# The query's chain one context block later on every engine, in a gated cross-attention and expert kernel

## The chip, the cores and the metric

The kernel runs on the 8 cores of one Trainium2 chip, 128 rows of the input on each core; all cores read the same context and the same weights and run the same program. The metric is the device time in microseconds (us) of the slowest core. Two runs of the kernel before are known, 302.12 and 308.94 us, and one profiled execution.

## The reference, cut to what matters

Two residual layers. The first attends from x (4 x 256 x 256) to a context of 4 x 1601 rows, taken together as 6404 keys; the second is a mixture of 64 experts with 8 chosen. Cut to the first layer, with its quantisations:

```python
q = (layernorm(x) @ Wq + bq).reshape(1, B * N, H, hd)           # 1024 rows, 16 heads of 16
kv = (cond @ Wkv + bkv).reshape(1, -1, 2, H, hd)                 # 6404 keys
q = _fq_sym(q * scale, axis=-1)                                  # rounded to 127 steps per row and head
k = _fq_sym(k, axis=-1)
v = _fq_sym(v, axis=2)                                           # one step per column, over all 6404 keys
attn = softmax(einsum('bhqd,bhkd->bhqk', q, k))
attn = _fq_unsigned(attn, axis=-1)                               # 255 steps
out = einsum('bhqk,bhkd->bhqd', attn, v) @ Wp + bp
x = x + tanh(g_xattn) * out
x = x + tanh(g_ffn) * ffn(layernorm(x))
```

## The kernel before, in words

The program is written by hand, engine by engine, with semaphores; nothing reorders it. It has three stages.

**The context stage** (to about 112 us) goes over 13 blocks of 512 keys (the last has 260). For block c TensorE projects the keys (`project_k`, into the PSUM tile pk), the values of block c-1 (`project_v`, into pv), and transposes three bf16 parts of the quantised keys of block c-1 (`turn_keys`, L790, into pt). Its loop variable c runs one ahead: pass c holds `project_k(c)`, `project_v(c-1)` and `turn_keys(c-1)`, in this order, except that pass 2 ends with `turn_keys(0)` and pass 3 has `turn_keys(1)` ahead of `project_v(2)`. Every projection is made of three matmuls (high by high, high by low, low by high), from a copy in reduced precision (`ctx_hi`, ScalarE L560) and its rest (`ctx_lo`, half of it on VectorE, L1056, and half on GpSimd, L454).

VectorE does for each block `quantise(c)`: L1094 the largest value of each head, L1095 and L1096 the step and its inverse, L1099 the rounded keys (kint, and with it pk may be overwritten: semaphore k_taken), L1104 the keys times their step (kq). Then `v_maxima` (L1109) and the next `split_low` (L1056). GpSimd makes from kq the two rests (L464 kr, L467 klo), then its own `split_low` (L454). ScalarE takes pv (L565), casts the next block (L560), takes pt (L574) and issues the stores of the keys. The queue of SP loads and copies.

`project_k(c)` waits until `quantise(c-1)` has passed L1099 and until both halves of `ctx_lo` of block c are there. pk has a single buffer, so TensorE and VectorE take turns on it. L1104 waits until the transposes of two blocks before are done.

**The query's chain** lies between these blocks. On VectorE pass 1 has `normalise_x` (L1071 to L1073) and, behind `split_low(3)`, `finish_h`: L107 to L110, four instructions on one value per partition, and L1078, which writes h (128x256). TensorE transposes h (L824) in pass 2, behind `project_v(1)` and ahead of `turn_keys(0)`; ScalarE takes it in pass 1 (L601); TensorE projects it in pass 3 (L812, four matmuls); VectorE adds the bias (L1142, L1143) in pass 4, makes the steps (L1145 to L1147) in pass 5, rounds (L1149, L1151) in pass 6; TensorE transposes qint in pass 7 (L829); ScalarE takes it (L609, L612) in pass 6 and issues three stores (L615); SP loads the result (L410) behind the copies of block 7. The largest values of the query's heads and, in most passes, those of the keys lie in the PSUM tile pq (`amax_near`), which the transposed qint also uses; in the pass that meets it, the keys' largest values lie in SBUF (`amax`).

**The attention stage** (about 112 to 245 us) goes over 16 heads, 7 pieces of scores each: TensorE scores, VectorE copies and maxima (L1174), ScalarE exponentials, GpSimd unpacking, TensorE the product with the values. It starts with a wait for the loaded query. **The expert stage** follows.

Of the kernel before, what the change touches and what calls it, by code (L numbers as in the profile page):

```python
# [29 lines left out]
NC = -(-NK // KC)  # L30
# [82 lines left out]
def program(nc, io):  # L113
    with ExitStack() as ctx:
# [104 lines left out]
        qmax, amax_near, vcol = pq[:, 0:H], pq[:, 3 * H:7 * H], pq[:, KC - KD:KC]  # L219
        amax_early = pq[:, D:D + 4 * H]  # L220
# [134 lines left out]
        def _(sp):  # L355
# [47 lines left out]
            for c in range(NC):  # L403
                near(c)
                if c >= NC - 2:
                    store(sp, c)
                if c == 7:
                    sp.wait_ge(q_stored, 16 * PARTS)
                    sp.wait_ge(made, 4)
                    sp.dma_start(qT[0:QR, :, :], qT_d.rearrange("g (h d) t n -> (d t) (g h) n", d=HD)).then_inc(q_loaded, 16)  # L410
# [143 lines left out]
        def _(act):  # L554
# [39 lines left out]
            for c in range(NC):  # L594
                if c == 2:
                    take_turned(1)
                    store(act, 1)
                take_v(c)
                if c == 1:
                    act.wait_ge(hT_turned, 1)  # L600
                    nc.scalar.copy(hT[:, :, :].rearrange("p k n -> p (k n)"), pq[:, 0:D]).then_inc(hT_ready, 1)  # L601
                if c + CTXS < NC:
                    split_high(c + CTXS)
                if c == 0:
                    act.wait_ge(qsteps, VAR1)
                    nc.scalar.activation(ln[:, 1:2], ln[:, 0:1], ACT.Sqrt).then_inc(root, 1)
                if c == 6:
                    act.wait_ge(q_turned, 1)
                    nc.scalar.copy(qturn[:, :, :].rearrange("p k n -> p (k n)"),  # L609
                                   pq[:, 0:P].bitcast(BF16)).then_inc(q_taken, 1)  # L610
                    act.wait_ge(made, 5)
                    nc.scalar.copy(q0[0:HD, :], pq[0:HD, 0:KC // 8].bitcast(BF16)).then_inc(q_taken, 1)  # L612
                    act.wait_ge(q_taken, 1)
                    for part in range(PARTS):
                        act.dma_start(qT_d[:, :, part, :].rearrange("g p n -> p g n"),  # L615
                                      qturn[:, :, :]).then_inc(q_stored, 16)
                if c == NC - 3:
                    act.wait_ge(ffn_in, 16 * 5)
                    nc.scalar.activation(tgates[:, :], gates[:, :], ACT.Tanh).then_inc(tanhs, 1)
                if 1 <= c < NC - 2:  # L620
                    take_turned(c if c > 1 else 0)
                    store(act, c if c > 1 else 0)
# [107 lines left out]
        def _(pe):  # L730
# [74 lines left out]
            for c in range(1, NC + 1):  # L805
                if c < NC:
                    project_k(c)
                if c == 3:
                    pe.wait_ge(hT_ready, 1)
                    pe.wait_ge(q_in, 32)  # L810
                    for k in range(KD):
                        mm = nc.tensor.matmul(pq[:, D:2 * D], hT[:, k, :], wq[:, k, :], start=(k == 0), stop=(k == KD - 1))  # L812
                    mm.then_inc(q_ready, 1)
                if c == 1:
                    pe.wait_ge(w_lo, 2)
                    pe.wait_ge(identb_ready, 1)
                if c == 3:
                    turn_keys(1)
                project_v(c - 1)
                if c == 2:  # L820
                    pe.wait_ge(ident_in, 16)
                    pe.wait_ge(h_ready, 1)
                    for k in range(KD):
                        mm = nc.tensor.transpose(pq[:, k * P:(k + 1) * P], h[:, k * P:(k + 1) * P], ident[:, :])  # L824
                    mm.then_inc(hT_turned, 1)
                if c == 7:
                    pe.wait_ge(qint_ready, 1)
                    for k in range(KD):
                        mm = nc.tensor.transpose(pq[:, 0:P].bitcast(BF16)[:, k * P:(k + 1) * P],  # L829
                                                 qint[:, k * P:(k + 1) * P], identb[:, :])  # L830
                    mm.then_inc(q_turned, 1)
                if 2 <= c < NC - 1:
                    turn_keys(c - 1 if c > 2 else 0)
# [211 lines left out]
        def _(dve):  # L1045
# [40 lines left out]
            def quantise(c):  # L1086

                n, b = tiles(c), c % 2
                peak = amax_early if c <= 1 else amax_near if 5 <= c < NC - 1 and c != 7 else amax
                if c == 8:  # L1090
                    dve.wait_ge(q_taken, 2)
                ph = heads(pk[:, 0:n, :])
                dve.wait_ge(k_ready, c + 1)
                kst.then(nc.vector.tensor_reduce(peak[:, 0:n * H], ph, AX.X, ALU.max, apply_absolute_value=True))  # L1094
                kst.then(nc.vector.tensor_scalar(kscale[:, 0:n * H], peak[:, 0:n * H], 1.0 / 127.0, QMIN, ALU.mult, ALU.max))  # L1095
                kst.then(nc.vector.reciprocal(kinv[:, 0:n * H], kscale[:, 0:n * H]))  # L1096
                if c == 1:
                    dve.wait_ge(k_first, 1)
                nc.vector.tensor_tensor(heads(kint[:, 0:n, :]), ph, last_axis(kinv[:, 0:n * H], HD),  # L1099
                                        ALU.mult).then_inc(k_taken, 1)  # L1100
                dve.wait_ge(k_taken, c + 1)
                if c >= 2:
                    dve.wait_ge(turned_ready, c - 1)
                nc.vector.tensor_tensor(heads(kq[:, b, 0:n, :]), heads(kint[:, 0:n, :]), last_axis(kscale[:, 0:n * H], HD),  # L1104
                                        ALU.mult).then_inc(kq_ready, 1)
# [24 lines left out]
            for c in range(NC):  # L1130
# [5 lines left out]
                if c == 1:  # L1136
                    normalise_x()
                    split_low(3)
                    finish_h()
                if c == 4:  # L1140
                    dve.wait_ge(q_ready, 1)
                    q.then(nc.vector.tensor_tensor(qf[:, :], qs, bq[:, :], ALU.add))  # L1142
                    q.then(nc.vector.tensor_reduce(qmax, qh, AX.X, ALU.max, apply_absolute_value=True))  # L1143
                if c == 5:
                    q.then(nc.vector.tensor_scalar(qscale[:, :], qmax, 1.0 / 127.0, 4 * QMIN, ALU.mult, ALU.max))  # L1145
                    q.then(nc.vector.reciprocal(qinv[:, :], qscale[:, :]))
                    q.then(nc.vector.tensor_scalar(sq[:, :], qmax, 0.25 / 127.0, QMIN, ALU.mult, ALU.max))  # L1147
                if c == 6:
                    q.then(nc.vector.tensor_tensor(qs.rearrange("p (h e) -> p h e", e=HD), qh, last_axis(qinv[:, :], HD),  # L1149
                                                   ALU.mult))  # L1150
                    nc.vector.tensor_scalar(qint[:, :], qs, ROUND, ROUND, ALU.add, ALU.subtract).then_inc(qint_ready, 1)  # L1151
# [150 lines left out]
```

## Time and profile before

| | us |
|---|---|
| two runs | 302.12, 308.94 (median 305.53) |
| profiled execution, its own time | 297.69 |
| span of its slowest core (core 7) | 295.9 |
| spans of all eight cores | 293.3 to 295.9 |
| busy on core 7: TensorE / VectorE / ScalarE / GpSimd | 266.5 / 255.8 / 211.9 / 210.8 |

A row of the trace gives the start and the duration of an instruction in us, its engine, line, operation, output and inputs, and in brackets how long the engine stood idle before it and what released it. PE is TensorE, DVE is VectorE, ACT is ScalarE, POOL is GpSimd; ACTq and SPq are instructions that issue transfers. Durations on POOL are rough.

### The profile page before, as it was taken

The page shows a single profiled execution, that of the slowest core. Times are in us where ns is not written, and L with a number is a line of the kernel's source. Part 1 is how long each engine was busy: PE and PEld are TensorE (multiplying, and loading weights), DVE is VectorE, ACT ScalarE, POOL GpSimd, SP SyncE. Part 2 cuts the span into 40 slices and gives each one's busy share as a digit, 9 for nine tenths or more (in the row PEclk, how much of TensorE's full clock was granted, in tenths as well). Part 3 has the DMA queues.
Part 4 walks back from the last instruction along what each step waited for, and adds up shares of the span by engine and source line. Part 5 has one row for each costly group of instructions (what it writes and reads, how often), then busy time and mean ns, then how long its engine had stood idle before and what let it go on. Part 6 is the DMA issues. An engine that isn't in the chain of part 4 may idle for free.

```text
span 295.9 us, 6420 instructions; the slowest of 8 cores (293.3 to 295.9 us)
## 1 busy us (share of the span) xinstructions
PE 266.5 (90%) x2581; PEld 204.5 (69%) x2581; DVE 255.8 (86%) x425; ACT 211.9 (72%) x203; POOL 210.8 (71%) x167
## 2 busy tenths in 40 slices
PE   6788799999999997987788888888888899999996
PEld 6676688888888885644455555555555698888885
DVE  5499799999899889999899999999999997786631
ACT  3652354444544359899989999999999897866631
POOL 8469574777677679889978888888888994342221
PEclk9999999999999999999899999999999999999999
DMA  5999744444575443597768774444400019997000
GB/s 157 265 346 302 138 115 113 106 110 106 125 135 116 108 109 94 64 164 161 155 155 190 192 188 84 83 84 88 81 11 2 0 27 255 316 350 258 1 1 18
DMA packets 22476, 39.73 MB, mean 134 GB/s; under 512 B 4205, under 2 KB 16958, under 8 KB 21822
## 3 DMA queue, kind: packets, MB, share of 16 engines
q1 hardware_dynamic: 14336, 32.02, 44.6%
q10 hardware_dynamic: 8110, 7.29, 9.3%
q8 instruction: 20, 0.33, 0.4%
q14 instruction: 10, 0.08, 0.1%
HBM read 29.17 MB, written 8.32 MB: 127 GB/s over the span
## 4 chain that ended last, share of the span: by engine, by line
PE 46%; DVE 40%; ACT 5%; POOL 3%; DMA 2%; issue 2%; SPq 1%; DVEq 0%; ACTq 0%
DVE s L1174 30%; PE pt L790 5%; PE pacc L1029 5%; ACT e L643 4%; PE pk L86 3%; PE pk L87 3%; PE pk L88 3%; PE pv L86 3%; PE pv L87 3%; PE pv L88 3%; PE pgu L86 3%; PE pgu L88 3%; DMA vT<-in_ctx 2%; PE pgu L87 2%; POOL pT L522 2%; PE po L913 2%
## 5 line engine op out<-in xcount | busy, mean ns | idle before, releaser
L1174 DVE TENSOR_SCALAR_CACHE_REDUCE s<-ps 128x1024 f32<-128x1024 f32 (+2 forms) x112 | 117.1, 1106 | 2.1 <-PE ps L868 1.9
L522 POOL TENSOR_SCALAR pT<-words 128x2048 bf16<-128x2048 uint8 (+1 forms) x56 | 87.3, 1577 | 8.9 <-ACT words L650 5.8
L643 ACT ACTIVATE e<-s,bias,sq 128x6404 uint8<-128x6404 f32 x15 | 86.0, 5731 | 1.1
L868 PE MATMUL ps<-kT,qT 128*128 128x512 bf16 (+2 forms) x208 | 62.8, 378 | 11.4 <-DVE s L1174 7.6
L565 ACT ACTIVATE vT<-pv,bv 128x512 f32<-128x512 f32 (+1 forms) x25 | 15.7, 677 | 40.2 <-PE pv L88 40.2
L464 POOL TENSOR_TENSOR kr<-kq 128x1024 f32<-128x1024 f32 (+1 forms) x13 | 24.7, 1899 | 26.0 <-DVE kq L1104 25.9
L86 PE MATMUL pk<-wkv_hi,ctx_hi 128*128 128x256 f32 x94 | 30.4, 324 | 5.2 <-DVE kint L1099 3.1
L868 PEld LDWEIGHTS ps<-kT,qT 128*128 128x128 bf16 x208 | 14.0, 98 | 28.7 <-DVE s L1174 25.1
L913 PEld LDWEIGHTS po<-v,pT 128*128 128x128 bf16 (+1 forms) x832 | 26.4, 96 | 9.3 <-POOL pT L522 6.1
L549 POOL TENSOR_TENSOR act_in<-gu,share 128x256 f32<-128x256 f32 (+1 forms) x17 | 11.6, 680 | 25.6 <-PE pat L1019 20.8
L896 PEld LDWEIGHTS pw<-ident,e 128*128 128x128 f32 x184 | 23.3, 144 | 9.2 <-issue 1.6
L913 PE MATMUL po<-v,pT 128*128 128x16 bf16 (+1 forms) x832 | 27.9, 170 | 1.6 <-POOL pT L522 0.9
L896 PE MATMUL pw<-ident,e 128*128 128x128 f32 x184 | 28.6, 279 | 0.0
L467 POOL TENSOR_TENSOR klo<-kr 128x1024 bf16<-128x1024 f32 (+1 forms) x13 | 27.3, 2098 | 1.0
L87 PE MATMUL pk<-wkv_lo,ctx_hi 128*128 128x256 f32 x94 | 26.5, 282 | 0.0
L88 PE MATMUL pk<-wkv_hi,ctx_lo 128*128 128x256 f32 x94 | 26.2, 278 | 0.0
L574 ACT COPY turned<-pt 128x1536 uint32<-128x1536 uint32 (+1 forms) x13 | 18.2, 1396 | 8.2 <-PE pt L790 6.7
L1214 DVE TENSOR_TENSOR w_lo<-w,w_hi 128x1024 fp32r<-128x1024 f32 x14 | 17.4, 1245 | 7.1 <-ACT w_hi L694 7.1
L86 PEld LDWEIGHTS pk<-wkv_hi,ctx_hi 128*128 128x128 f32 x94 | 18.2, 193 | 5.9 <-issue 5.9
L454 POOL TENSOR_TENSOR ctx_lo<-vT,ctx_hi 128x512 fp32r<-128x512 f32 (+2 forms) x13 | 17.0, 1305 | 5.3 <-ACT ctx_hi L560 5.3
L86 PE MATMUL pv<-ctx_hi,wkv_hi 128*128 128x512 f32 (+1 forms) x50 | 20.7, 414 | 0.1
L87 PE MATMUL pv<-ctx_lo,wkv_hi 128*128 128x512 f32 (+1 forms) x50 | 19.6, 392 | 0.0
(203 smaller groups left out, 630.4 us busy)
## 6 DMA issues: line engine op xcount, KB each, us to landing
w<-in_experts SPq DMA_DIRECT2D x16, 768.0 KB, 10.6
kT<-kT_parts SPq DMA_DIRECT2D x13, 600.4 KB, 6.5
vT<-in_ctx SPq DMA_DIRECT2D x11, 512.0 KB, 12.1
kT_parts<-turned ACTq DMA_DIRECT2D x11, 384.0 KB, 6.6
kT_parts<-turned ACTq DMA_DIRECT2D x11, 240.0 KB, 4.3
kT<-turned SPq DMA_DIRECT2D x36, 48.0 KB, 3.8
wkv<-in_Wkv SPq DMA_DIRECT2D x2, 256.0 KB, 6.1
vT<-in_ctx SPq DMA_DIRECT2D x2, 256.0 KB, 4.9
```

The lines of the kernel that those rows point to most:

```text
L86: nc.tensor.matmul(out, a_hi, b_hi, start=start, stop=False)
L87: nc.tensor.matmul(out, a_hi, b_lo, start=False, stop=False)
L88: return nc.tensor.matmul(out, a_lo, b_hi, start=False, stop=stop)
L464: pool.tensor_tensor(flat(kr1[:, b])[:, 0:n], flat(kq[:, b])[:, 0:n], split_view(kq, b)[:, 0:n], ALU.subtract).then_inc(rest_ready, 1)
L467: pool.tensor_tensor(klo[b][:, :, :].rearrange("p i d -> p (i d)")[:, 0:n], flat(kr1[:, b])[:, 0:n], split_view(kr1, b)[:, 0:n], ALU.subtr ...
L522: nc.gpsimd.tensor_scalar(*unpacking(u % 2, g), 1.0, 0.0, ALU.mult, ALU.add).then_inc(unpacked, 1)
L574: nc.scalar.copy(turned[:, c % 2].bitcast(U32)[:, :, :, 0:w], pt[:, :, :, :].bitcast(U32)[:, :, :, 0:w]).then_inc(turned_taken, 1)
L643: nc.scalar.activation(e8[:, u % 2, :], s[:, u % 2, :], ACT.Exp, bias=bias[:, u % 2:u % 2 + 1], scale=sq[:, u:u + 1], accum_out=sums[:, u: ...
L868: mm = nc.tensor.matmul(ps[:, piece_buffer(u, c), b - a:b - a + m], qT[:, u, :], kT[:, u % NEAR, b:b + m], start=True, stop=True)
L896: mm = nc.tensor.transpose(out[0:m, (t % 4) * P:(t % 4 + 1) * P], ew[:, t * P:t * P + m], ident[:, :])
L913: mm = nc.tensor.matmul(po[:, u * HD:(u + 1) * HD], pT[0:m, u % 2, t, :], v[0:m, u, t, :], start=(t == 16 * order[0]), stop=(t == min(16 * ...
L1174: nc.vector.tensor_scalar(s[:, j, a:a + w], ps[:, piece_buffer(u, c), 0:w], 1.0, None, ALU.mult, ALU.max, accum_out=smax[:, j, c:c + 1]).t ...
```

## The change

Every part of the query's chain behind `normalise_x` moves by one block. `finish_h` moves from behind `split_low(3)` in VectorE's pass 1 to behind `quantise(2)`, ahead of `v_maxima`'s place and `split_low(4)` in pass 2. The choice of where the largest values are kept moves with it.

```diff
@@ SP
-                if c == 7:
+                if c == 8:
                     sp.wait_ge(q_stored, 16 * PARTS)
                     sp.wait_ge(made, 4)
                     sp.dma_start(qT[0:QR, :, :], ...).then_inc(q_loaded, 16)
@@ ScalarE
-                if c == 1:
+                if c == 2:
                     act.wait_ge(hT_turned, 1)
                     nc.scalar.copy(hT..., pq[:, 0:D]).then_inc(hT_ready, 1)
-                if c == 6:
+                if c == 7:
                     act.wait_ge(q_turned, 1)
                     ...
@@ TensorE
-                if c == 3:
+                if c == 4:
                     pe.wait_ge(hT_ready, 1)
                     ...
-                if c == 2:
+                if c == 3:
                     pe.wait_ge(ident_in, 16)
                     pe.wait_ge(h_ready, 1)
                     ...
-                if c == 7:
+                if c == 8:
                     pe.wait_ge(qint_ready, 1)
                     ...
@@ VectorE, quantise
-                peak = amax_early if c <= 1 else amax_near if 5 <= c < NC - 1 and c != 7 else amax
-                if c == 8:
+                peak = amax_early if c <= 1 else amax_near if 6 <= c < NC - 1 and c != 8 else amax
+                if c == 9:
                     dve.wait_ge(q_taken, 2)
@@ VectorE, the loop
                 if c == 1:
                     normalise_x()
                     split_low(3)
+                if c == 2:
                     finish_h()
-                if c == 4:
+                if c == 5:
                     dve.wait_ge(q_ready, 1)
                     ...
-                if c == 5:
+                if c == 6:
                     ...
-                if c == 6:
+                if c == 7:
                     ...
```

## Rows read from the trace of the kernel before

**Rows 1.** The page, the chain that ended last, share by engine.

```profile
PE 46%; DVE 40%; ACT 5%; POOL 3%; DMA 2%; issue 2%; SPq 1%; DVEq 0%; ACTq 0%
```

**Rows 2.** Busy time of a stretch, core 7: length, PE, PEld, DVE, ACT, POOL, PEclk, DMA.

```profile
35.00:105.00 70.00, 70.00 (x605) 61.59 (x605) 63.53 (x71) 32.88 (x40) 47.92 (x28) 1.00 0.51 117
```

**Rows 3.** Timeline of VectorE, core 7, from `finish_h` to block 3.

```profile
25.57 0.15 DVE L107 RECIPROCAL ln<-ln 128x1 f32<-128x1 f32 x1
...
26.26 0.56 DVE L110 TENSOR_TENSOR ln<-ln 128x1 f32<-128x1 f32 x1
26.85 2.08 DVE L1078 SCALAR_TENSOR_TENSOR h<-x,mv,ln 128x256 f32<-128x256 f32 x1
28.86 1.21 DVE L1094 TENSOR_REDUCE amax<-pk 128x64 f32<-128x1024 f32 x1
30.10 0.63 DVE L1095 TENSOR_SCALAR kscale<-amax 128x64 f32<-128x64 f32 x1
...
31.36 1.23 DVE L1099 TENSOR_TENSOR kint<-pk,kinv 128x1024 int8<-128x1024 f32 x1
32.62 1.22 DVE L1104 TENSOR_TENSOR kq<-kint,kscale 128x1024 f32<-128x1024 int8 x1
33.76 0.69 DVE L1056 TENSOR_TENSOR ctx_lo<-vT,ctx_hi 128x512 fp32r<-128x512 f32 x1
36.33 1.23 DVE L1094 TENSOR_REDUCE amax<-pk 128x64 f32<-128x1024 f32 x1 [1.89 <-PE pk L749]
```

**Rows 4.** Timeline of GpSimd, core 7, the same stretch.

```profile
25.07 1.74 POOL L454 TENSOR_TENSOR ctx_lo<-vT,ctx_hi 128x512 fp32r<-128x512 f32 x1
26.76 1.89 POOL L464 TENSOR_TENSOR kr<-kq 128x1024 f32<-128x1024 f32 x1
28.73 1.95 POOL L467 TENSOR_TENSOR klo<-kr 128x1024 bf16<-128x1024 f32 x1
33.92 2.28 POOL L464 TENSOR_TENSOR kr<-kq 128x1024 f32<-128x1024 f32 x1 [3.24 <-DVE kq L1104]
```

**Rows 5.** Timeline of TensorE, core 7: the two waits, then the first matmuls of blocks 5 and 6.

```profile
29.08 0.41 PE L824 MATMUL pq<-ident,h 128*128 128x128 f32 x2 [1.33 <-DVE h L1078]
...
32.73 0.36 PE L86 MATMUL pk<-wkv_hi,ctx_hi 128*128 128x256 f32 x1 [1.90 <-DVE kint L1099]
...
50.08 0.37 PE L86 MATMUL pk<-wkv_hi,ctx_hi 128*128 128x256 f32 x1
...
57.64 0.37 PE L86 MATMUL pk<-wkv_hi,ctx_hi 128*128 128x256 f32 x1
```

**Rows 6.** Timeline of VectorE, core 7, blocks 3 to 5, and 9.

```profile
44.62 1.20 DVE L1056 TENSOR_TENSOR ctx_lo<-vT,ctx_hi 128x512 fp32r<-128x512 f32 x1
46.14 1.22 DVE L1094 TENSOR_REDUCE amax<-pk 128x64 f32<-128x1024 f32 x1 [0.32 <-PE pk L749]
...
48.22 1.23 DVE L1099 TENSOR_TENSOR kint<-pk,kinv 128x1024 int8<-128x1024 f32 x1
...
50.62 0.42 DVE L1142 TENSOR_TENSOR qf<-pq,bq 128x256 f32<-128x256 f32 x1
...
52.67 0.68 DVE L1056 TENSOR_TENSOR ctx_lo<-vT,ctx_hi 128x512 fp32r<-128x512 f32 x1
...
82.20 1.47 DVE L1056 TENSOR_TENSOR ctx_lo<-vT,ctx_hi 128x512 fp32r<-128x512 f32 x1
```

**Rows 7.** Timeline of GpSimd, core 7, block 4.

```profile
52.76 2.35 POOL L467 TENSOR_TENSOR klo<-kr 128x1024 bf16<-128x1024 f32 x1
```

**Rows 8.** Timeline of SP's queue, core 7.

```profile
85.02 0.98 SPq L410 DMA_DIRECT2D qT<-qT_rows  x1
```

**Rows 9.** The DMA issues: size, and time to landing.

```profile
qT<-qT_rows SPq DMA_DIRECT2D x1, 192.0 KB, 6.1
```

**Rows 10.** Busy time of a stretch, core 4, columns as above.

```profile
30.00:35.00 5.00, 3.10 (x20) 2.77 (x17) 3.75 (x5) 1.70 (x2) 1.76 (x2) 0.75 0.65 105
```

**Rows 11.** Timeline of VectorE, core 4, block 3.

```profile
37.30 1.23 DVE L1094 TENSOR_REDUCE amax<-pk 128x64 f32<-128x1024 f32 x1 [3.44 <-PE pk L749]
```

## The prediction, made before the changed kernel ran

> **What bounds the kernel now.** I read the chain of waits first: TensorE holds 46% and VectorE 40% of it [rows 1]. In order of time it stays on VectorE until L1099 of block 2 ends at 32.59 (31.36 + 1.23), and is then on TensorE for the rest of the context stage. The table of stretches says the same: from 35 to 105 us TensorE is busy 70.00 of 70.00, VectorE 63.53, ScalarE 32.88 [rows 2]. So in that long stretch nothing that leaves VectorE, ScalarE or GpSimd pays, and what TensorE starts earlier at its beginning is kept to its end, as long as the other engines keep up. The timelines of the stretch ahead of it show where TensorE waits: 1.33 us for h, then 1.90 us for L1099 of block 2; a pass of it then takes 57.64 - 50.08 = 7.56 us [rows 5]. Both lie behind the same piece of VectorE's work, `finish_h`: it starts at 25.57, L1078 inside it takes 2.08, and `quantise(2)` begins at 28.86 [rows 3]. Its length is 28.86 - 25.57 = 3.29 us. The keys of block 2 are complete before it starts, since TensorE goes on to the values long before.
>
> **What the small instructions of `finish_h` wait for.** L110 works on one value per partition and takes 0.56; it ends at 26.82, just when GpSimd's L454 ends (25.07 + 1.74 = 26.81). L1078 starts at 26.85, when GpSimd's kr has been running since 26.76, and ends at 28.93, 0.28 behind kr's end of 28.65 [rows 3, 4]. L1095 takes 0.63 at 30.10, until klo ends at 30.68; in block 4 the way from L1094 to L1099 is 2.08 long in place of 2.50, 0.42 less. L1056 takes 0.69 at 33.76, 1.20 at 44.62 and 1.47 at 82.20 [rows 3, 6]. In the other direction kr takes 2.28 at 33.92 beside L1056, and 1.89 at 26.76. So an instruction of VectorE with its inputs in SBUF, such as these, waits for the whole instruction of GpSimd that is running, and whoever comes first goes on. The Trainium skill's page "SBUF — State Buffer", section "Who interferes with whom", states the same as an exclusive lock on a shared port pair, for VectorE instructions with two SBUF inputs or in a two-port mode. By that rule, the trace agrees. It speaks against this change: `finish_h` is moved to just behind kq, which starts two long GpSimd instructions. Were there no such blocking, L1095 of block 2 would take what it takes unhindered, `quantise(3)` would not be held up, and the sum below would be -3.3 us; with it the sum is -1.0.
>
> **The change part by part.**
>
> *`finish_h` out of pass 1.* `quantise(2)` starts at 25.57 in place of 28.86. L1094 reads PSUM and takes 1.24 to the next issue: L1095 is issued at 26.81, 0.05 behind kr's start at 26.76 [rows 4]. L1078 lost at a distance of 0.09, so I let L1095 lose too: it ends at 28.65 + 0.05 = 28.70. From there as before: 0.63 to L1099's start (31.36 - 30.73), 1.23 in it: L1099 ends at 30.56, and `project_k(3)` starts 0.14 later, at 30.70, against 32.73: **2.03 us earlier**. If L1095 wins, L1099 ends 3.29 + 0.43 = 3.7 earlier: the upper end. The wait of 1.33 for h goes, and the other shrinks.
>
> *`finish_h` into pass 2.* L1104 (kq) starts at 30.59 and its successor at 31.75. kr of block 2 starts 1.30 behind kq's start (33.92 - 32.62), at 31.9, and runs 1.89 to 33.8. L107 to L109 take 0.69 to L110's issue (26.26 - 25.57), at 32.44; L110 waits for kr, to 33.80; L1078 is issued at 33.84. klo follows kr by 0.08 (28.73 against 28.65), at 33.87. L1078 would come 0.03 ahead of it; in block 4 L1056 at 52.67 came 0.09 ahead of klo at 52.76 and went on, and klo took 2.35 [rows 6, 7]. I take the nearest row, and let L1078 win: 33.84 to 34.26 (0.42, what L1142 takes for as many elements [rows 6]). klo has by then been waiting, takes the port and ends at 36.15; `split_low(4)` (L1056), issued at 34.2, waits for it and ends at 36.7. `quantise(3)` starts at 36.6, against 36.33 [rows 3]. The ends of this step: 34.85, if L1056 goes ahead of klo; 37.8, if L1078 loses to klo (to 35.8) and L1056 then to L454 (to 37.3).
>
> *TensorE.* `turn_keys(0)` starts at once behind `project_v(1)`, `project_k(3)` at 30.70. The two transposes of h (0.41 [rows 5]) move from pass 2 to 3, the four matmuls of L812 from pass 3 to 4, still ahead of block 5: the way from block 3's first matmul to block 5's, 50.08 - 32.73 = 17.35, grows by 0.4 at most. h is ready at 34.3, or at 36.1 with the late end; TensorE comes to its transposes behind `project_k(3)`, `turn_keys(1)` and `project_v(2)`, together as long as a pass, at 30.70 + 7.56 = 38.3. The moved wait costs nothing; without that cover `turn_keys(2)` and all behind it would stand. `project_k(4)` needs L1099 of block 3: 36.6 + 2.08 + 1.23 = 39.9, about when TensorE gets there (50.08 - 7.56 - 2.03 = 40.5, less L812, plus L824).
>
> *VectorE up to block 5.* From there VectorE has no slack. Before, 44.62 - 36.33 = 8.29 lie between the start of `quantise(3)` and L1056, 0.42 of it L1095's wait, which now finds klo done: L1056 is issued at 36.6 + 7.87 = 44.5. kq of block 3 starts at 39.95, kr 1.30 later and 1.89 long, klo 0.08 behind it: to 45.1. L1056 waits for klo and ends 0.56 behind (twice the 0.28 of L1078, for twice the elements), at 45.7, and `quantise(4)` starts at 45.63 (46.14 before). Its L1099 ends 3.31 later (48.22 + 1.23 - 46.14), at 48.94, and `project_k(5)` starts 0.14 later, at 49.07, against 50.08 [rows 5, 6]: **1.0 us earlier**. TensorE alone would have been ready at 50.08 - 2.03 = 48.05, so half of the gain is given back in a new wait of 1.0 us there (0.6 if the transposes of h add their 0.4). With `quantise(3)` at 34.85 the whole 2.03 are kept; with 37.8, `quantise(4)` starts at 46.8 and `project_k(5)` at 50.25, 0.2 later than before.
>
> *The rest of VectorE's chain.* L1142 and L1143 leave pass 4 for 5, L1145 to L1147 5 for 6, L1149 and L1151 6 for 7: each set two or three instructions, the largest like L1142 at 0.42, so at most 0.9 a pass. What covers it is the wait for the port: in a pass without them L1056 takes 1.47 [rows 6] because it waits for kr, and with them it comes as kr ends (0.68 at 52.67). Without that cover pass 7 would be up to 0.9 longer; L1099 of a block is done 50.08 - 49.45 = 0.6 before TensorE wants it, and VectorE is busy only 63.53 of 70, 0.7 idle in a pass, so 0.9 would be used up within two passes and TensorE lose 0.3 at most. I take nothing.
>
> *ScalarE, and the two queues.* ScalarE is busy 32.88 of 70 us [rows 2], so it is idle for some 4 us of each pass. L601 in pass 2 stands behind the take of pv and is released when the transposes of h end, right after; behind it wait a cast and a copy of pt, both wanted by TensorE some us later. The copies L609 and L612 and the three issues of L615, with the copy of pt behind them, move one pass on, into the same slack. On SP the load L410 is issued behind the copies of block 8 in place of 7: 7.56 - 1.0 later than 85.02 [rows 8], and behind those copies' own issues, by 94; its 0.98 us end before the next copies are due, a pass on. It lands 6.1 later [rows 9], by 101; the scores want it when the stage ends, after the 105 us of rows 2. If this cover went, the first scores would wait for it. Block 7's choice of place for the largest values goes to block 8, block 5's from PSUM to SBUF: the most this can cost is L1095's wait for klo, 0.42 as in block 2, in the same slack.
>
> *Sum.* -1.0 us at block 5. From there TensorE's 7.56 per block hold to the end of the stage, and attention and experts start from it with all their waits relative. Profiled execution: 297.69 - 1.0 = 296.7. It is 7.8 under the median of the two runs (305.53); of the three executions known (297.69, 302.12, 308.94) the middle one is 302.12, and I set the change against that: **301.1 us**. A measurement of this kernel tells about 2% from no change, some 6 us.
>
> **The rivals.**
>
> *The full gain is kept.* L1056 goes ahead of the waiting klo (for it: both are issued back to back on VectorE; against it: at 26.8 GpSimd's kr went in between L110 and L1078), or the port does not matter there. 2.0 us, to 3.3 with L1095 winning: 295.7 on the profiled scale. Chance 0.27.
>
> *Nothing is left.* Some other wait at block 3 or 4 (ScalarE's take of pv, `ctx_lo` of GpSimd, which needs klo to end first) eats the rest: 297.7. Chance 0.13.
>
> *Slower: the port is lost three times.* Place: L110, L1078 and L1056 in pass 2. For it: the distance of 0.03 at L1078 is under any that I have a row for. Price: `quantise(3)` at 37.8, 0.2 us behind at block 5, 0.6 if L1095 and L1056 of block 3 wait as before (9.42 from 36.33 to the end of L1056 at 45.75): 297.9 to 298.3. It decides from the point where `quantise(4)` starts after 46.6. Chance 0.13.
>
> *The clock falls in the new wait.* On core 4 TensorE's granted clock was 0.75 of full from 30 to 35 us, that is partly at 1.2 GHz, after the same idle times, and VectorE waited 3.44 where core 7's waited 1.89 [rows 3, 10, 11]: 1.55 us. If the new wait ahead of block 5 does this to the slowest core: -1.0 + 1.55, 298.2. Against it: core 7 had the same 1.90 of waiting [rows 5] and lost nothing. Chance 0.07.
>
> **How the numbers follow.** The forecast has 0.40. All cases lie between 294.4 and 298.3 on the profiled scale, far inside 2%; what is left for the two sides is the spread of runs, 302.12 to 308.94 for one kernel. Faster by over 2%: 0.06; within: 0.90; slower: 0.04. The range should leave out 2 in 10: it takes the low end of the mechanisms at the profiled execution (297.69 - 2.03 = 295.7) and the forecast at the higher run (308.94 - 1.0 = 307.9).
>
> **What would show it.** Right: L1094 of block 2 at 25.6; L1095 there 1.9 us long; block 3's first matmul 2.0 us earlier; L1078 0.4 us long and L1056 behind it some 2.4; a new wait of about 1 us ahead of block 5's first matmul; block 12 1.0 us earlier; no wait at the scores for L410. Wrong: `quantise(3)` before 35.5 or after 37; a wait ahead of a later block; a context stage that starts otherwise. The prediction falls if TensorE is idle in the later blocks, or if attention takes back what it was given.

## The result and the profile after

| | before | after |
|---|---|---|
| median of the runs of the comparison, us | 299.22 (42 runs, 297.57 to 320.0) | 297.87 (43 runs, 296.26 to 317.22) |
| ratio of the times, 95% interval | | 0.9957 (0.9942 to 0.9971) |
| profiled execution, its own time / span of its slowest core | 297.69 / 295.9 (core 7) | 298.36 / 296.6 (core 5) |

The change made the kernel faster, by 1.35 us by the medians and by 0.43% by the ratio. The ratio, and every figure below that is taken over the runs' cores, leaves out the runs that a die in a slower state had disturbed. The one profiled execution of the kernel after is 0.67 us slower than that of the kernel before. So this gain doesn't show in two profiles, and the question is where it lies.

The profile after is of core 5, which began late: `quantise(2)` starts at 27.33 where I forecast 25.57, so 1.76 is to be taken from its times. The timeline of VectorE, columns as in the rows ahead of the prediction:

```profile
27.33 1.21 DVE L1094 TENSOR_REDUCE amax<-pk 128x64 f32<-128x1024 f32 x1
28.58 1.88 DVE L1095 TENSOR_SCALAR kscale<-amax 128x64 f32<-128x64 f32 x1
...
31.09 1.23 DVE L1099 TENSOR_TENSOR kint<-pk,kinv 128x1024 int8<-128x1024 f32 x1
32.35 1.22 DVE L1104 TENSOR_TENSOR kq<-kint,kscale 128x1024 f32<-128x1024 int8 x1
...
34.18 1.38 DVE L110 TENSOR_TENSOR ln<-ln 128x1 f32<-128x1 f32 x1
35.59 2.20 DVE L1078 SCALAR_TENSOR_TENSOR h<-x,mv,ln 128x256 f32<-128x256 f32 x1
37.72 1.78 DVE L1056 TENSOR_TENSOR ctx_lo<-vT,ctx_hi 128x512 fp32r<-128x512 f32 x1
39.42 1.21 DVE L1094 TENSOR_REDUCE amax<-pk 128x64 f32<-128x1024 f32 x1
...
48.38 1.21 DVE L1094 TENSOR_REDUCE amax<-pk 128x64 f32<-128x1024 f32 x1
```

And GpSimd beside it:

```profile
28.52 1.89 POOL L464 TENSOR_TENSOR kr<-kq 128x1024 f32<-128x1024 f32 x1
30.49 1.89 POOL L467 TENSOR_TENSOR klo<-kr 128x1024 bf16<-128x1024 f32 x1
33.65 1.89 POOL L464 TENSOR_TENSOR kr<-kq 128x1024 f32<-128x1024 f32 x1 [1.27 <-DVE kq L1104]
35.62 1.90 POOL L467 TENSOR_TENSOR klo<-kr 128x1024 bf16<-128x1024 f32 x1
37.47 1.47 POOL L454 TENSOR_TENSOR ctx_lo<-vT,ctx_hi 128x512 fp32r<-128x512 f32 x1
```

Read them side by side. L1095 is issued 0.06 behind kr and ends at 30.46, 0.05 behind kr's end at 30.41. L110 ends at 35.56, 0.02 behind the next kr. L1078 is issued at 35.59, 0.03 **ahead** of klo's recorded start at 35.62, and yet it waits for the whole of klo (to 37.52) and ends at 37.79. L1056 then waits for GpSimd's L454 (to 38.94) and ends at 39.50. L107 to L109, which stand between kq and L110 and also work on one value per partition, did not wait: L109 takes 0.16 at 33.99, with kr running since 33.65. The four that did, waited one after another for four of GpSimd, and `quantise(3)` starts at 39.42, which is 37.66 on the old scale, 1.33 later than before [rows 3].

The timeline of TensorE, in the brackets what it waited for:

```profile
32.46 0.36 PE L86 MATMUL pk<-wkv_hi,ctx_hi 128*128 128x256 f32 x1 [1.76 <-DVE kint L1099]
...
42.85 0.36 PE L86 MATMUL pk<-wkv_hi,ctx_hi 128*128 128x256 f32 x1 [1.07 <-DVE kint L1099]
...
51.81 0.36 PE L86 MATMUL pk<-wkv_hi,ctx_hi 128*128 128x256 f32 x1 [0.37 <-DVE kint L1099]
```

Block 3 starts at 30.70 on the old scale, 2.03 earlier than before [rows 5]: this was given. Block 5 starts at 50.05, where it started at 50.08 [rows 5]: all of it was given back. The way from block 3's first matmul to block 5's is 19.35 in place of 17.35: waits of 1.07 and 0.37, and 0.56 besides, 0.22 of it the transposes of h, which now lie there. The waits themselves changed: before there were 1.33 and 1.90 within 5 us, now there are 1.76, 1.07 and 0.37, spread over 21 us.

Each run lists the span and the mean granted clock of every core. The mean clock falls in steps of some 0.006, and the spans go with it. In the runs of the kernel before beside the experiments, on three chips, the median span of a core is 294.3 us with no step lost (59 core spans), 295.5 with one (208), 296.9 with two (123) and 298.3 with three (34). The time of a run is that of its slowest core and 1.8 us more. "Lost steps" below is (1 - mean clock) / 0.0061, averaged over cores and runs; "full-clock span" is the median span of the cores that lost none. In these words, after: 0.67 lost steps a core, full-clock span 294.2. The tail is what differs most: the slowest core had lost two steps or more in 47 of the 53 runs of the kernel before, and in 18 of the 40 after.

### The profile page after: what moved, and what is told of

It reads as the page before. It is cut to its first block, busy times and chain, and to the rows that moved or that the text cites. A ratio compares the mean times of both kernels' runs of the same rounds, so it can differ in the third digit from the quotient of the medians.

```text
span 296.6 us, 6420 instructions; the slowest of 8 cores (293.5 to 296.6 us)
## 1 busy us (share of the span) xinstructions
PE 266.9 (90%) x2581; PEld 205.0 (69%) x2581; DVE 259.6 (88%) x425; ACT 211.7 (71%) x203; POOL 210.4 (71%) x167
## 4 chain that ended last, share of the span: by engine, by line
DVE 48%; PE 40%; ACT 5%; POOL 3%; DMA 2%; issue 2%; DVEq 0%; ACTq 0%
DVE s L1175 31%; PE pacc L1029 5%; PE pt L790 4%; ACT e L643 4%; PE pk L86 3%; PE pgu L86 3%; PE pgu L88 3%; PE pk L87 2%; PE pgu L87 2%; PE pk L88 2%; PE pv L86 2%; PE pv L87 2%; PE pv L88 2%; DVE kint L1099 2%; DMA wkv<-in_Wkv 2%; DVE kq L1104 2%
## 5 line engine op out<-in xcount | busy, mean ns | idle before, releaser
L868 PE MATMUL ps<-kT,qT 128*128 128x512 bf16 (+2 forms) x208 | 61.9, 374 | 11.5 <-DVE s L1175 7.3
L896 PEld LDWEIGHTS pw<-ident,e 128*128 128x128 f32 x184 | 22.5, 141 | 8.6 <-issue 0.7
L896 PE MATMUL pw<-ident,e 128*128 128x128 f32 x184 | 27.7, 273 | 0.0
L574 ACT COPY turned<-pt 128x1536 uint32<-128x1536 uint32 (+1 forms) x13 | 18.2, 1399 | 6.5 <-PE pt L790 5.0
L454 POOL TENSOR_TENSOR ctx_lo<-vT,ctx_hi 128x512 fp32r<-128x512 f32 (+2 forms) x13 | 17.3, 1333 | 3.6 <-ACT ctx_hi L560 3.5
```

Of the source, the lines that this page charges most:

```text
L574: nc.scalar.copy(turned[:, c % 2].bitcast(U32)[:, :, :, 0:w], pt[:, :, :, :].bitcast(U32)[:, :, :, 0:w]).then_inc(turned_taken, 1)
L868: mm = nc.tensor.matmul(ps[:, piece_buffer(u, c), b - a:b - a + m], qT[:, u, :], kT[:, u % NEAR, b:b + m], start=True, stop=True)
L896: mm = nc.tensor.transpose(out[0:m, (t % 4) * P:(t % 4 + 1) * P], ew[:, t * P:t * P + m], ident[:, :])
```

## The experiments

Two theories stood after the comparison. A: the typical core gained nothing, because the port took back what the wait gave, and the 1.35 us come from fewer falls of TensorE's clock on the slowest core. B: every core is faster by about as much. The kernel before ran beside each kernel on the same chip. e2, e5, e9 and e10 are edits of the kernel before, e6 is a part of the change, and the others are edits of the changed kernel, e4 with that of e3, e8, e11 and e12 with that of e4.

| kernel | ratio, 95% interval | lost steps: it, and before on its chip | full-clock span: it, and before |
|---|---|---|---|
| e1 changed kernel again | 0.9947 (0.9926 to 0.9967) | 0.71, 1.41 | 294.5, 294.2 |
| e2 before, both waits filled | 0.9945 (0.9925 to 0.9966) | 0.73, 1.41 | 294.55, 294.2 |
| e3 finish_h ahead of kq | 0.9893 (0.9865 to 0.9921) | 0.67, 1.41 | 293.05, 294.2 |
| e4 the same, peak in PSUM | 0.9886 (0.9858 to 0.9914) | 0.80, 1.41 | 292.0, 294.2 |
| e5 before, second wait filled | 1.0027 (0.9996 to 1.0059) | 0.97, 1.32 | 294.3, 294.2 |
| e6 front half of the change | 0.9939 (0.9914 to 0.9964) | 0.68, 1.32 | 294.2, 294.2 |
| e7 changed, split_low first | 0.9886 (0.9862 to 0.9909) | 0.61, 1.32 | 292.9, 294.2 |
| e8 as e4, small loads late | 0.9847 (0.9818 to 0.9876) | 0.64, 1.32 | 291.1, 294.2 |
| e9 before, first wait filled | 0.9996 (0.9978 to 1.0014) | 1.15, 1.27 | 294.7, 294.4 |
| e10 as e2 again | 0.9971 (0.9952 to 0.9989) | 0.75, 1.27 | 294.65, 294.4 |
| e11 as e8 again | 0.9848 (0.9822 to 0.9875) | 0.80, 1.27 | 291.4, 294.4 |
| e12 as e8, a wait filled | 0.9834 (0.9809 to 0.9859) | 0.48, 1.27 | 291.5, 294.4 |

The second table is worked out from the timelines: the us between the starts of L1094 of one block and the next, on cores with no clock lost there.

| kernel | 1 to 2 | 2 to 3 | 3 to 4 | 4 to 5 | sum |
|---|---|---|---|---|---|
| before | 10.95 | 7.48 | 9.81 | 7.56 | 35.80 |
| after | 7.67 | 12.08 | 8.96 | 7.05 | 35.76 |
| e3 | 7.67 | 8.73 | 10.56 | 7.05 | 34.01 |
| e4 | 7.67 | 7.24 | 10.54 | 7.05 | 32.50 |
| e7 | 7.67 | 10.76 | 8.96 | 7.04 | 34.43 |

### e1: the changed kernel again

> The changed kernel once more, beside the kernel before, to look at the spans of all eight cores in every run and not only at the slowest. In the profile of the changed kernel VectorE lost the port three times (L110 1.38 us, L1078 2.20, L1056 1.78), and on each core block 5 starts within 0.1 us of where it did, counted from the end of L1056 in pass 1. Theory A (the tail): the typical core is no faster (median of the core spans within 0.3 us of the kernel before), and the 1.3 us by which the runs are faster come from fewer cores on which TensorE's clock falls behind the two waits of 1.33 and 1.90 us, which are now one of about 1.8 and one of 1.0: the median of the slowest cores falls by 1 to 1.5 us, that of all cores by under 0.3. Theory B (a shift): every core is 1.0 to 1.4 us faster, so that the median over cores falls as much as the slowest.

The slowest core's span has the median 296.45 against 298.35 before, the median over all cores is 295.2 against 296.1, and a core at full clock is not faster (294.5 against 294.2, and 294.2 in the 40 runs of the comparison). That is A, with one number of mine off: I had given the median core under 0.3 us, and it gained 0.9. It loses steps too, 0.71 in place of 1.41, so it is part of the same gain. B would have had the full-clock span fall by 1.0 to 1.4.

### e2: the kernel before with TensorE kept busy in its two waits

```diff
                 if c == 2:
                     pe.wait_ge(ident_in, 16)
+                    stay_awake(20, pq[:, D:D + P])
                     pe.wait_ge(h_ready, 1)
                     ...
                 if 2 <= c < NC - 1:
                     turn_keys(c - 1 if c > 2 else 0)
+                if c == 2:
+                    pe.wait_ge(hT_ready, 1)
+                    stay_awake(28, pq[:, D:D + P])
```

> The kernel before, with TensorE kept busy in its two waits of pass 2: 20 matmuls of 128 columns (some 1.3 us) ahead of the wait for h, and 28 (some 1.8 us) ahead of the wait for L1099 of block 2. No wait is removed. Theory A (the clock falls behind these waits on some core in many runs): the slowest core is faster by up to the 1.3 us that the change gave, 0.3 to 1.3, and the clock of the stretch from 30 to 40 us is full on every core. Theory B (a shift of every core by less waiting): nothing, within 0.3 us, or slower by some 0.1 by the added matmuls.

No wait is gone and none of the change's moves is made, and the time is that of the changed kernel: 0.9945, lost steps 0.73 against 1.41, full-clock span no shorter. The slowest core had lost two steps or more in 1 of 7 runs, and in 3 of 10 when the same kernel ran again (e10). That decides for A. The table of stretches of core 4, from 30 to 35 us:

```profile
30.00:35.00 5.00, 4.60 (x68) 4.37 (x65) 4.86 (x6) 2.76 (x3) 1.76 (x2) 1.00 0.45 109
```

TensorE is busy 4.60 us of 5 in place of 3.10, and the granted clock is 1.00, as on all eight cores of this execution, where core 4 of before had 0.75 [rows 10].

### e3: `finish_h` one instruction earlier

```diff
@@ quantise, behind L1099 and ahead of L1104
+                if c == 2:
+                    finish_h()
@@ the loop
-                if c == 2:
-                    finish_h()
```

> The changed kernel with finish_h moved by one instruction: in quantise(2) between L1099 and L1104, so ahead of kq and not behind it, when GpSimd has nothing to do but end klo of block 1. If the port is what ate the gain, L110, L1078 and the L1056 behind kq wait for nothing (0.2, 0.4 and 0.7 us), quantise(3) starts on the arrival of its keys, 3.5 us earlier than in the changed kernel, and block 5 starts 2.0 us earlier than in the kernel before: 2.0 us off every core, 1.9 faster than the changed kernel on the median core. If the gain of the change was a tail only and block 5 is bound by something else, under 0.5 us.

VectorE on core 4; kq has here the line L1106:

```profile
31.27 0.16 DVE L110 TENSOR_TENSOR ln<-ln 128x1 f32<-128x1 f32 x1
31.46 0.48 DVE L1078 SCALAR_TENSOR_TENSOR h<-x,mv,ln 128x256 f32<-128x256 f32 x1
31.86 1.22 DVE L1106 TENSOR_TENSOR kq<-kint,kscale 128x1024 f32<-128x1024 int8 x1
33.00 0.69 DVE L1056 TENSOR_TENSOR ctx_lo<-vT,ctx_hi 128x512 fp32r<-128x512 f32 x1
34.42 1.23 DVE L1094 TENSOR_REDUCE amax<-pk 128x64 f32<-128x1024 f32 x1 [0.74 <-PE pk L749]
35.68 1.77 DVE L1095 TENSOR_SCALAR kscale<-amax 128x64 f32<-128x64 f32 x1
```

The same instructions take 0.16, 0.48 and 0.69 in place of 1.38, 2.20 and 1.78, and VectorE waits for its keys again. Their 4.03 us of waiting were the port's. 1.8 us come off the way to block 5 (forecast 2.0). The full-clock span falls by 1.15 only, where I expected 2.0 off every core; what took the rest is not shown, but for one core whose step from block 4 to 5 is 8.96 (under e4). The last row is what came next: L1095 of block 3 now meets klo and takes 1.77.

### e4: and the largest values of block 2 in PSUM

```diff
-                peak = amax_early if c <= 1 else ...
+                peak = amax_early if c <= 2 else ...
```

> As the run with finish_h ahead of kq, and the largest values of block 2 kept in PSUM (pq) and not in SBUF, so that L1095 has its input in PSUM. If L1095's 1.88 us in the changed kernel are a wait for GpSimd's port, it takes 0.2 us, L1099 of block 2 ends 1.65 us earlier, and block 3 starts 1.6 to 1.7 us earlier still: 3.3 to 3.7 us earlier than in the kernel before, with most of it kept, 3 us off every core. If it is not the port, L1095 keeps its 1.9 us and the time is that of the other run.

```profile
26.42 0.22 DVE L1095 TENSOR_SCALAR kscale<-pq 128x64 f32<-128x64 f32 x1
```

This is VectorE on core 4: with its input in PSUM the same instruction takes 0.22 where it took 1.88, with GpSimd at work beside it in both (kr, 1.89 us from 26.36). The way to block 5 is 3.3 us shorter than before, as expected. But the full-clock span is 2.2 shorter where I expected 3, and the time is only that of e3 (0.9886 against 0.9893, the intervals overlap). Four of the eight cores lose some of it ahead of block 5, for two reasons. The first, ScalarE on core 1:

```profile
30.66 1.55 ACTq L350 DMA_DIRECT2D kT_parts<-turned  x2
...
38.04 1.07 ACT L560 CAST ctx_hi<-vT 128x1024 fp32r<-128x1024 f32 x1
44.32 1.44 ACT L574 COPY turned<-pt 128x1536 uint32<-128x1536 uint32 x1 [5.20 <-DMA kT_parts<-turned]
```

The copy of pt for block 2 goes into the buffer of block 0 and waits until that block is stored. The store was issued at 30.66 and lets go at 44.32; TensorE waits 1.21 for the copy ahead of its transposes, and the step from block 4 to 5 is 8.97 in place of 7.05. It is 8.96 on core 0 as well. One core of e1 had the same (30.02 to 47.34, 8.96), and one of e3 (31.18 to 44.54, 8.96).

The second reason is the port again. On cores 5 and 6 the step is 7.83. VectorE and GpSimd on core 4, which loses nothing:

```profile
36.18 2.35 DVE L1106 TENSOR_TENSOR kq<-kint,kscale 128x1024 f32<-128x1024 int8 x1
36.18 1.27 POOL L454 TENSOR_TENSOR ctx_lo<-vT,ctx_hi 128x512 fp32r<-128x512 f32 x1
```

And on core 5, with TensorE's first matmul of block 4:

```profile
36.23 1.23 DVE L1106 TENSOR_TENSOR kq<-kint,kscale 128x1024 f32<-128x1024 int8 x1
36.24 2.35 POOL L454 TENSOR_TENSOR ctx_lo<-vT,ctx_hi 128x512 fp32r<-128x512 f32 x1
38.69 0.36 PE L86 MATMUL pk<-wkv_hi,ctx_hi 128*128 128x256 f32 x1 [0.67 <-issue]
```

On core 4 GpSimd went first and kq waited, at no cost. On core 5 kq went first, and GpSimd's half of `ctx_lo` ends at 38.59. `project_k(4)` needs it and starts at 38.69, where on core 4 it follows the transposes at once, at 37.77. In e4, e8, e11 and e12 the two instructions meet on 31 cores, with recorded starts at most 0.01 apart. VectorE goes first on seven of them, and these are the seven whose step is 7.82 or 7.83. The near copies of block 0 are not the cause: the copy of pt waits 2.80 for them on core 4 and 0.81 on core 5.

### e5 and e9: one wait filled, the other left

```diff
@@ e5: e2 without
-                    stay_awake(20, pq[:, D:D + P])
@@ e9: e2 without
-                    pe.wait_ge(hT_ready, 1)
-                    stay_awake(28, pq[:, D:D + P])
```

> The kernel before with only the second of its two waits in pass 2 filled: 28 matmuls (1.8 us) in the wait for L1099 of block 2, nothing in the 1.33 us ahead of h. With both filled the slowest core was 1.6 us faster, the clock stood at full on more cores (lost steps of 0.006 in the mean clock: 0.73 a core in place of 1.41), and the span of a core at full clock was the same. If the fall of the clock comes from the longer wait of 1.90, most of this returns: ratio 0.995 to 0.996, 0.7 to 0.9 steps. If both waits together make it, about half: ratio 0.997 to 0.998, 1.0 to 1.2 steps. If the earlier wait makes it: no difference, 1.4 steps.

> The kernel before with only the first wait filled: 20 matmuls (1.3 us) ahead of the wait for h, nothing in the 1.90 us ahead of L1099 of block 2. Filling the second alone gave no time (ratio 1.003, interval to 1.006), filling both gave 0.9945. If the clock falls because of the two idle times coming close after one another, filling either should do the same, so this one gives as little: ratio 0.998 to 1.001. If the wait for h, the first, is the one that makes the clock fall, this gives all: ratio 0.994 to 0.996, some 0.7 lost steps a core against 1.3 to 1.4. In either case the span of a core at full clock stays at that of the kernel before, 294.2.

Neither alone gives time: 1.0027 and 0.9996. The lost steps fall to 0.97 and 1.15, between before and both filled. The slowest core had lost two steps or more in 7 of 10 runs of e5 and in 5 of 12 of e9. In e9 the step from block 2 to 3 is 9.02 on two of eight cores. Core 6 there, TensorE: the wait, and the bias matmuls (L749) that end each of the four tiles of block 3's keys.

```profile
32.19 0.36 PE L86 MATMUL pk<-wkv_hi,ctx_hi 128*128 128x256 f32 x1 [1.96 <-DVE kint L1100]
32.97 0.28 PE L749 MATMUL pk<-bk,ones 128*128 128x256 bf16 x1
34.20 0.44 PE L749 MATMUL pk<-bk,ones 128*128 128x256 bf16 x1
35.72 0.44 PE L749 MATMUL pk<-bk,ones 128*128 128x256 bf16 x1
37.01 0.28 PE L749 MATMUL pk<-bk,ones 128*128 128x256 bf16 x1
```

The tiles come 1.23, 1.52 and 1.29 apart, where they come 0.83 or 0.84 apart on core 7 of the kernel before, at full clock. The granted clock of core 6 is 1.00 from 32 to 33 us, 0.65, 0.50, 0.50 and 0.65 in the next four, and 1.00 again from 37: from the second tile on TensorE runs at 1.2 GHz in place of 2.4 for a while, after waiting 1.96 us. So the clock can fall behind the longer wait with the other filled. It need not: cores 0, 1 and 3 waited the same 1.96 and kept their clock. That filling it alone brings no time is not explained. In e5's profile the clock is down in the same place on one core (0.83 from 30 to 40 us), behind a wait of 2.30 for h.

### e10: both waits filled, again

> The kernel before with both waits filled, once more, now beside the one with only the first filled: ratio 0.994 to 0.997 to the kernel before and 0.7 to 0.8 lost steps a core if what was measured first holds; near 1.000 if it was chance.

0.9971, beside e9's 0.9996, and 0.75 lost steps. The first measurement holds in sign; its size is 1.6 us on one chip and 0.9 on the other. One of its eight cores still took 8.66 from block 2 to 3; its clock had fallen earlier (0.79 from 20 to 25 us, 0.87 to 30).

### e6: the front half alone

```diff
@@ from the change: ScalarE L601, TensorE L824 and L812, finish_h
@@ not from it: VectorE L1142 to L1151, TensorE L829, ScalarE L609, SP L410, the choice of peak
```

> Only the front half of the change: finish_h, the transposes of h, their take and the projection one block later; VectorE's steps and rounding of the query, the transposes of qint, the stores and the load where they were before, in passes 4 to 7. If the back half is free, as forecast, this is the changed kernel: ratio to the kernel before 0.994 to 0.997, span of a core at full clock within 0.2 us of the changed kernel's. If the back half costs or gives something, the full-clock span differs by 0.3 us or more (L1142 in pass 4 adds 0.9 to the pass in which VectorE has no slack: block 6 would come up to 0.4 later).

0.9939 and a full-clock span of 294.2: the changed kernel. L1142 in pass 4 makes the step from block 4 to 5 7.11 in place of 7.05 and the next 7.48 in place of 7.55. The back half of the chain is free, as forecast.

### e7: `split_low(4)` ahead of `finish_h`

```diff
                 if c == 2:
+                    split_low(4)
                     finish_h()
```

> The changed kernel with VectorE's split_low(4) ahead of finish_h in pass 2. Port theory: L1056 comes 0.15 us ahead of GpSimd's kr, goes through in 0.7 us and pushes kr back by 0.4; L110 then waits for kr, L1078 for klo (0.03 us too late again), but nothing of VectorE's waits for a third instruction of GpSimd: quantise(3) starts 1.3 us earlier than in the changed kernel and block 5's first matmul 1.2 earlier. Span at full clock 1.2 us under the changed kernel's, ratio 0.990 to 0.992. If VectorE's long instructions there are long for another reason than the order at the port, the order changes nothing: under 0.3 us.

VectorE on core 2, and GpSimd:

```profile
31.72 0.68 DVE L1056 TENSOR_TENSOR ctx_lo<-vT,ctx_hi 128x512 fp32r<-128x512 f32 x1
...
33.01 1.16 DVE L110 TENSOR_TENSOR ln<-ln 128x1 f32<-128x1 f32 x1
34.21 2.20 DVE L1078 SCALAR_TENSOR_TENSOR h<-x,mv,ln 128x256 f32<-128x256 f32 x1
36.33 1.21 DVE L1094 TENSOR_REDUCE amax<-pk 128x64 f32<-128x1024 f32 x1
```

```profile
31.88 2.28 POOL L464 TENSOR_TENSOR kr<-kq 128x1024 f32<-128x1024 f32 x1 [1.26 <-DVE kq L1104]
34.23 1.89 POOL L467 TENSOR_TENSOR klo<-kr 128x1024 bf16<-128x1024 f32 x1
```

The order at the port is the mechanism: L1056, 0.16 ahead of kr, goes through in 0.68 and makes kr 0.39 longer; L1078, issued 0.02 ahead of klo, waits for it all the same. The step from block 2 to 3 is 1.32 shorter than after the change (forecast 1.3), the full-clock span 1.3 shorter, the time 3.4 us under before. One line in another place is worth more than the whole change.

### e8 and e11: the small loads later

```diff
@@ SP: from behind the last context load to behind near(3)
-            for dst, src in ((wp...), (bp...), (gates...), (gates...), (router...)):
-                sp.dma_start(dst, src).then_inc(ffn_in, 16)
             for c in range(NC):
                 near(c)
+                if c == 3:
+                    for dst, src in (...):
+                        sp.dma_start(dst, src).then_inc(ffn_in, 16)
```

> The run with finish_h ahead of kq and block 2's largest values in PSUM, with the five small loads behind the context's (Wp, bp, the gates, the router: 0.45 MB) issued by SP behind the near copies of block 3 in place of ahead of block 0's. In that run ScalarE's copy of pt for block 2 waited for the store or the near copies of block 0, issued at about 30.7, until 39.8 to 44.3, and on 4 of 8 cores TensorE then waited up to 1.2 us for it ahead of the transposes of block 3 (1.9 us lost). If the store is late because loads are in front of it in the 16 engines, the 1.3 us of loads less bring it 1 us forward: such losses on 0 to 2 cores, the median core 0.5 to 1 us faster, the slowest 1 faster, ratio about 0.985. If the store is late by its own issue or by the context's loads alone: as that run, 0.988 to 0.989.

> The fastest version so far once more, beside the same with a filled wait: ratio 0.985, full-clock span 291.1, no copy of pt that waits for the store of block 0.

ScalarE on core 1 of e8 (L575 is the copy that was L574):

```profile
37.75 1.07 ACT L561 CAST ctx_hi<-vT 128x1024 fp32r<-128x1024 f32 x1
38.70 1.47 ACT L575 COPY turned<-pt 128x1536 uint32<-128x1536 uint32 x1
```

The copy waits for nothing. In e4 it waited 3.45 to 5.31 us for the store of block 0 on five cores; in e8, e11 and e12 it waits for that store on one core of 24, for 0.26 us. So it was the small loads that held the store up. No core of e8's profile loses in the step from block 4 to 5. Two of e11's and three of e12's lose 0.8, all by the port as in e4, and none loses 1.9. Ratio 0.9847 and 0.9848, full-clock span 291.1 and 291.4, against 0.9886 and 292.0 of e4.

### e12: and the wait of pass 2 filled

```diff
                 project_v(c - 1)
+                if c == 1:
+                    pe.wait_ge(k_taken, 1)
+                    stay_awake(20, pk_first[:, 0, 0:P])
```

> The fastest version with the one wait of TensorE that is left in its first passes filled: 20 matmuls of 128 columns (1.3 us) behind project_v(0), in the 1.2 to 1.8 us until L1099 of block 1 is done. If the lost clock steps of its cores (0.64 a core) come partly from this wait, they fall to 0.3 to 0.5 and the slowest core is 0.3 to 0.8 us faster than without. If they come from the start and from the start of the attention stage, where the row of that stage is 1.0 us longer on 2 to 3 cores of 8 in every kernel, nothing changes (within 0.3 us).

0.9834 is the lowest ratio of all, and 294.75 us the same median as e8's, on another chip; beside e11's 0.9848 the intervals overlap by far. The lost steps are 0.48 against 0.80, the median slowest span is 293.0 against 293.65, with six runs each: the direction expected, not proven.

## Why the prediction was right and wrong, point by point

**The time.** 301.1 was forecast, 297.87 is the median. Two steps failed. The one that set the number is the last of the sum: "the middle one is 302.12, and I set the change against that". It set a term of 1.0 us against three executions that lie 11 us apart. Over 42 runs the kernel before stands at 299.22; 302.12 and 308.94 were both far over its middle, the profiled 297.69 near its lowest. Against the median I was shown, 301.1 was 1.4% less, of which only 0.3% had a mechanism. The measured difference is 1.35. The other step is the 1.0 us itself, below.

**Faster, within, slower.** I held within 2% for the likeliest (0.90) and it is within 2%, yet 0.43% is clear of the noise, since many runs told apart what I had called one range. I forecast the sign right, for a reason that did not hold.

**`finish_h` out of pass 1.** Right. L1095 was to lose the port and take 1.9 us: 1.88. Block 3's first matmul 2.03 us earlier: 2.03, with 1.76 taken off. For the case in which L1095 wins the prediction has L1099 3.7 earlier and a gain of 3.3, and doesn't say what takes the rest; in e4, where L1095 takes 0.22, 3.3 reach block 5.

**`finish_h` into pass 2.** Here the step failed: "I take the nearest row, and let L1078 win". It lost, with 0.03 us in its favour by the recorded starts. The row I took had 0.09 in favour; I put a distance of a third of it on the same side. What came was the rival in which the port is lost three times, to which I had given 0.13: `quantise(3)` at 37.8 forecast, 37.66 measured; block 5 0.2 later forecast, 0.03 earlier measured. The term of 1.0 us measured 0.0.

**VectorE up to block 5.** The chain behind `quantise(3)` was right: 8.96 us to `quantise(4)` measured, 9.0 in my case of 37.8.

**The clock.** I read core 4's lost 1.55 us [rows 10, 11] as an accident that the new wait might repeat, with 0.07, as a loss. It was the other way about. The kernel before had it in the two waits of pass 2, the changed kernel has less of it, and the slowest core sets the time. "Core 7 had the same 1.90 of waiting and lost nothing" is no argument where eight cores run and the worst counts. The gain of 1.35 us is this, since e2 gets it with the waits in place. The profiles bear it out in part. The granted clock is down between 30 and 40 us on 4 of 24 cores of before, e5 and e9, and on none of the 88 cores of the other eleven profiles. But 0.7 lost steps a core would be five or six cores of eight, and the one profile of before shows one there (it has 0.9 lost steps a core in all, where the runs of before have 1.3 to 1.4). So that filling the waits gives the gain is shown, and where in the span most of the clock was lost is not. That the forecast of a gain came true was luck: its mechanism gave nothing.

**The back half, the queues.** Right. e6 gives the time of the changed kernel. In the profile after, SP issues L410 at 94.28, 92.5 with 1.76 taken off, and the scores don't wait for it. The cover that I named holds in pass 7.

**What the Trainium skill's page "SBUF — State Buffer", section "Who interferes with whom", states** of the shared port pair, that it is an exclusive lock and not a shared bandwidth, is what the traces show. L1095 takes 1.88 with its input in SBUF and 0.22 with it in PSUM (e4), beside a working GpSimd both times. The prediction's "whoever comes first goes on" holds by the recorded starts at 0.09 and 0.16 us, and not at 0.03 and less (L1078, and kq against `ctx_lo` in e4). Its "small instructions" were too wide: L107 to L109 do not wait.

**What stays open.** How the falls of the clock divide over the two waits: filling either alone gave no time. And what the remaining 0.5 to 0.8 lost steps are: from L1094 of block 12 to the end of the span a core takes 188.9 to 190.0 us, before and after alike. The three cores over 189.1 in each of the two profiles are those whose clock fell between 130 and 150 us, in the attention stage, which none of these kernels touched.

## What to carry to other kernels

A small VectorE instruction such as L110 or L1095, with its inputs in SBUF, costs what GpSimd has just started; look for the place in the order where GpSimd waits for VectorE and put it ahead of what starts GpSimd again, or give it an operand in PSUM. On a program of eight cores read the spans and clocks of all cores over many runs, since a fall of the clock is part of nearly every run's time (the slowest core had lost a step in 52 of 53 runs before and 39 of 40 after), and a short idle time of TensorE can be worth more as such than as waiting. And set a difference of 1 us only against a base known to within less than that.

## What the runs showed that I had not expected

- The recorded starts are not the order at the port: L1078 started 0.03 (after) and 0.02 (e7) ahead of klo and waited for all of it; L1056, 0.09 ahead [rows 6, 7] and 0.16 ahead (e7), went through. With starts at most 0.01 apart, GpSimd went first on 24 cores and VectorE on 7 (e4, e8, e11, e12).
- The mean granted clock of a core comes in steps of some 0.006, each with 1.2 to 1.4 us of span in the kernel before (294.3, 295.5, 296.9, 298.3 with none, one, two and three). In the changed kernel the first costs 0.7 (294.2, 294.9).
- 48 matmuls that compute nothing, in waits that stay as long as they were, took 1.6 us off the kernel before on one chip and 0.9 on another.
- The two stores of a block, 240 and 384 KB, issued in the time of the context's loads let go their buffer 14 to 17 us later on some cores (30.66 to 44.32 in e4, 30.02 to 47.34 in e1), and this becomes the next wait once VectorE is faster.
